# A graph network of two layers: the second chunk of layer 0 gathered in packed tiles

## What was changed

Chunk 1 is packed as the others are: 196 gathers and 220 steps, its index turned from steps to tiles with two transposes and two products, its ring slots loaded into registers. The ring of 32 goes on from chunk 0 to chunk 1. The short index ring, its refills, its gather loop and its tables (`ordered_tiles`, `ordered_tile_offsets`, `tile_counts`) are gone. The groups of 20 steps become one run of steps, and ScalarE's and GpSimd's hardware loops are written out. The chunk sizes become a list, which still holds 200 columns four times. The core of the diff:

```diff
-    READY = [(EP * CC + (P - 1) * NB) * (k + 1) // (NB * P) for k in range(NB)]
-    PACKED = (0, 2, 3)
+    def last_apart(s):
+        return s == NS - 1
+    def begins(s, k):
+        return EP * CCS[s] * k // (NB - 1 if last_apart(s) else NB)
+    def ends(s, k):
+        return TS[s] if k == NB - 1 else begins(s, k + 1) // P + k + 1
+    READY = [ends(CH - 1, k) for k in range(NB)]
...
             def gathers(s, table):
                 pool.wait_ge(s_index, s + 1)
-                for t in range(TG):
-                    g = nth(s) * TG + t
+                for t in range(TGS[s]):
+                    g = GS[s] + t
                     if t % RF == 0:
-                        if before_t < 0 and s == NS - 1:
-                            before_t, m = before_t + TG, s - 1
+                        if before_t < 0 and s not in (0, CH):
+                            before_t, m = before_t + TGS[s - 1], s - 1
                         if before_t >= 0:
-                            pool.wait_ge(s_msg, m * T + min(T - 1, before_t + NB - 1) + 1)
+                            pool.wait_ge(s_msg, MS[m] + min(TS[m] - 1, before_t + NB - 1) + 1)
...
-            packed_gathers(0, table0)
-            with pool.Fori(0, TI) as i:
-                for u in range(U):
-                    if u % RF == 0:
-                        pool.wait_ge(s_idx, i * (U // RF) + (u // RF + 1))
-                        pool.nop(nofuse=True)
-                    pool.indirect_dma_start(
-                        out=rows[:, u, :], out_offset=None, in_=table0[:, :],
-                        in_offset=bass.IndirectOffsetOnAxis(ap=idx_ring[:, u:u + 1], axis=0),
-                    ).then_inc(s_gather[u], 16)
+            for s in range(CH):
+                gathers(s, table0)
...
-            def refill(s, u, t):
-                nc.scalar.activation(idx_ring[:, u:u + RF], idx[s % 2][:, ds(t, RF)], ACT.Copy).then_inc(s_idx, 1)
...
             def phase(m):
-                sort = m + 1 < NS
-                feed(m, 0, sort, False)
-                with act.Fori(1, SI) as i:
-                    feed(m, i, sort, False)
-                feed(m, TI - 1, False, True)
+                for c in range(0, CCS[m + 1], G):
+                    sort_group(m + 1, c)
...
             def positions(s):
-                if s in PACKED:
-                    step(V.tensor_copy(key_hi[:, :], tile_i))
-                    step(V.tensor_scalar(rank_i, tmp_i[:, :], RANK_UNIT.bit_length() - 1, None, ALU.logical_shift_right))
-                    step(V.tensor_copy(row_f[:, :], rank_i))
-                    V.tensor_tensor(pos_t[s % 2][:, :], key_hi[:, :], row_f[:, :], ALU.add)
-                else:
-                    V.tensor_copy(pos_t[s % 2][:, :], tile_i)
+                step(V.tensor_copy(tile_f, tile_i))
+                step(V.tensor_scalar(rank_i, as_i, RANK_UNIT.bit_length() - 1, None, ALU.logical_shift_right))
+                step(V.tensor_copy(rank_f, rank_i))
+                V.tensor_tensor(own(pos_t[s % 2], s), tile_f, rank_f, ALU.add)
...
+            def next_side(m, t):
+                u = t - (TS[m] - ENDING)
+                s = m + 1
+                if u == BEHIND[s] + (3 if s < CH else 2):
+                    decode_index(s)
+                if u == (13 if s < CH else 9):
+                    turn_index(s)
+                if u == (14 if s < CH else 11):
+                    decode_local(s)
+                if u == (16 if s < CH else 13):
+                    tile_index(s)
...
                 if c == 52:
-                    ordered_tiles(1)
+                    begin_blocks(1)
                 if c == 62:
-                    ordered_tile_offsets(1)
+                    step_tiles(1)
...
-            def message(i, u):
-                pe.wait_ge(s_ohm, i * U + (u + 1 + T))
-                pe.wait_ge(s_gather[u], i * 16 + 16)
-                if u % 2 == 0:
-                    pe.wait_ge(s_acc, i * U + (u + 3 - RING + T))
-                TE.matmul(message_bank(1, i * U + u), oh_m[:, u % OR, :], rows[:, u, :],
-                          start=True, stop=True).then_inc(s_msg, 1)
...
             def step_message(m, t, slot):
-                u = t % U
-                pe.wait_ge(s_ohm, t + 1 + m * T)
-                if t == 0 or NEED[t] > NEED[t - 1]:
+                pe.wait_ge(s_ohm, MS[m] + t + 1)
+                if t == 0 or NEED[m][t] > NEED[m][t - 1]:
...
+                        u = t - (TS[m] - ENDING)
+                        if u == (11 if m + 1 < CH else 6):
+                            turn_index(m + 1)
+                        if u == (15 if m + 1 < CH else 10):
+                            tile_index(m + 1)
...
-            pe.wait_ge(s_decoded, CH)
             pe.wait_ge(s_w, 16 * (1 + KC))
-            sort_edges(CH, "open")
-            for i in range(TI):
-                def side(i, u):
-                    table_part(i * U + u)
-                    ranks(CH + 1, i, u)
-                    if i == TI - 1:
-                        turns(CH, u)
-                group(1, i, first=i == 0, last=i == TI - 1, sort=True, side=side)
+            phase(1, side=table_part)
```

More of the change, by code:

```diff
@@ L26, in gnn_kernel @@
     CH = 2
[L27 to L33, removed]
-    G = 5
+    CCS = (200, 200, 200, 200)
+    NS = len(CCS)
+    CC = max(CCS)
+    G = 5
+    OFF = [sum(CCS[0 if s < CH else CH:s]) for s in range(NS)]
+    TGS = [-(-EP * c // P) for c in CCS]
+    TS = [tg + NB - 1 for tg in TGS]
+    T, TG = max(TS), max(TGS)
+    MS = [sum(TS[:s]) for s in range(NS + 1)]
+    GS = [sum(TGS[:s]) for s in range(NS + 1)]
     FR = 4
@@ L41, in gnn_kernel, with at_step, columns_at, every @@
     RING = 4
-    BEHIND = (0, 8, 3, 3)
+    RR = 32
+    ENDING = 20
+    assert EP * EC == E and sum(CCS[:CH]) == EC == sum(CCS[CH:])
+    assert all(c % G == 0 and EP * c % P and tg % RF == 0 and t % LAG == 0 and P < t <= 2 * P and RR < tg < 256
+               for c, tg, t in zip(CCS, TGS, TS))
+    BEHIND = (0, 8, 3, 3)
+    def at_step(m, c):
+        return c * (TS[m] - ENDING) // CCS[m + 1]
+    def columns_at(m, t):
+        return [c for c in range(CCS[m + 1]) if at_step(m, c) == t]
+    def every(m):
+        return 4 if TS[m] > 190 else 2
+    def chain(m):
+        return every(m) * NB
+    def place_step(m, j):
+        first, last = chain(m) + 24, TS[m] - ENDING + 2
+        return first + j * (last - first) // (PAIRS - 1)
     TU = 5
-    SI = CC // U
-    assert SI * U == CC and SI == TI - 1 and 2 * TU * TU == SI * TU and NB == TU * TU
     SG = 8
@@ L53, in gnn_kernel @@
     CP = 125
-    CQ = CC - CP
+    CQ = CCS[0] - CP
     FIRST = [b * 9 // 2 for b in range(NB)]
     MORE = 75
-    assert CP % G == 0 and MORE % G == 0 and FIRST[-1] < CP
-    READY = [(EP * CC + (P - 1) * NB) * (k + 1) // (NB * P) for k in range(NB)]
-    TG = -(-EP * CC // P)
-    RR = 32
-    PACKED = (0, 2, 3)
[L69 to L74, removed]
+    assert CP % G == 0 and MORE % G == 0 and FIRST[-1] < CP and NB == TU * TU
+    def last_apart(s):
[4 more added lines that the diff above has]
+        return TS[s] if k == NB - 1 else begins(s, k + 1) // P + k + 1
+    ENDED = [ends(NS - 1, k) for k in range(NB)]
+    READY = [ends(CH - 1, k) for k in range(NB)]
+    NEED = [[t - min(k for k in range(NB) if t < ends(s, k)) for t in range(TS[s])] for s in range(NS)]
+    assert all(0 <= b - a <= 1 for n in NEED for a, b in zip(n, n[1:])) and all(n[-1] == tg - 1 for n, tg in zip(NEED, TGS))
     RANK_UNIT = 32768
@@ L83, in gnn_kernel @@
     HEAD = 18
+    HELD = 20
     NSF = (5, 5, 2, 2)
@@ L92, in gnn_kernel @@
     back_rows = scattered.rearrange("(p t) k -> p (t k)", p=P)
-    def nth(s):
-        return PACKED.index(s)
     def col0(s):
-        return CP + (s - 1) * CC if s else 0
+        return CP + sum(CCS[1:s]) if s else 0
     ctx = ExitStack()
@@ L188, in gnn_kernel @@
         ready_row = sb("ready_row", [1, NB], i32)
-        tile_off = [sb(f"tile_off{k}", [1, T], i32) for k in range(NS - 1)]
+        tile_off = [sb(f"tile_off{k}", [1, T], i32) for k in range(3)]
         order_row = sb("order_row", [NB, KP])
@@ L194, in gnn_kernel @@
         begin_end_i = sb("begin_end_i", [NB, 2], i32)
-        slot_off = [sb(f"slot_off{k}", [1, T], i32) for k in range(len(PACKED))]
+        slot_off = [sb(f"slot_off{k}", [1, T], i32) for k in range(3)]
         tile_col = sb("tile_col", [P, 2])
-        at_tile = [sb(f"at_tile{k}", [P, 2, TG]) for k in range(CH)]
+        at_tile = [sb(f"at_tile{k}", [P, 2, TG]) for k in range(2)]
         idx_T = sb("idx_T", [P, 2, P])
@@ L472, in _ @@
             for s in range(CH, NS):
-                packed_gathers(s, table1)
+                gathers(s, table1)
         @block.scalar
@@ L546, in _, with sort_group @@
                 table0_part(c)
-            def refill(s, u, t):
-                nc.scalar.activation(idx_ring[:, u:u + RF], idx[s % 2][:, ds(t, RF)], ACT.Copy).then_inc(s_idx, 1)
[L551 to L567, removed]
```

(226 more changed lines are left out.)

369 lines of the change are left out of this document (133 added, 236 removed).

## The program it belongs to

```python
h = jnp.maximum(_layernorm(x, axis=-1), 0.0)
# layer 0: edges go from src to dst, with weights
support = h @ L0_gnn_weight
x = x + jax.ops.segment_sum(support[src] * edge_weight[:, None], dst, num_segments=3125) + L0_gnn_bias
h = jnp.maximum(_layernorm(x, axis=-1), 0.0)
# layer 1: eight relations; gathered by (edge_type, dst), summed by src
xt = jnp.einsum('ni,rio->rno', h, L1_gnn_weight)
x = x + jax.nn.relu(jax.ops.segment_sum(xt[edge_type_8, dst], src, num_segments=3125) + L1_gnn_bias)
```

## Baseline

| | |
|---|---|
| time, median of 3 runs | 1273.19 us (1272.36 to 1273.23) |
| span of the profiled execution | 1270.2 us |
| busy PE / PEld / DVE / ACT / POOL | 1014.3 / 732.0 / 990.8 / 747.0 / 883.4 us |
| gathers, packed (L455) | 588, 971 ns mean |
| gathers of chunk 1 (L466) | 220, 981 ns mean |
| products, packed (L1323) | 1320 instructions, 459 ns mean |
| products of chunk 1 (L1304) | 440 instructions, 396 ns mean |
| refills of the short ring (L549) | 55, 226 ns mean |

### Its profile

One profiled execution on the slowest core, in us unless ns is written; L12 is line 12 of the kernel. 1 busy time (PEld: TensorE's weight loads), 2 busy tenths in 40 slices (PEclk: granted clock), 3 DMA queues, 4 the chain that ended last, 5 costly groups with the idle time before them and its releaser, 6 DMA issues.

```text
span 1270.2 us, 22991 instructions
## 1 busy us (share of the span) xinstructions
PE 1014.3 (80%) x5329; PEld 732.0 (58%) x5329; DVE 990.8 (78%) x3440; ACT 747.0 (59%) x1984; POOL 883.4 (70%) x897
## 2 busy tenths in 40 slices
PE   4488968897998579999999996777777776776665
PEld 3377847775777458777777774454444433433332
DVE  7999979999999997778878657767777655555554
ACT  4799639998899378876788546667667100000000
POOL 1687657777777777776667406777777777777775
PEclk7799979999899799999999998989999878778888
DMA  5011223333333536665556843333333333334433
GB/s 150 2 27 36 46 72 106 103 103 99 101 103 101 170 93 186 196 194 174 164 177 185 151 152 100 107 103 104 103 104 104 106 112 116 117 117 119 121 117 93
DMA packets 82260, 147.23 MB, mean 116 GB/s; under 512 B 17878, under 2 KB 56244, under 8 KB 82148
## 3 DMA queue, kind: packets, MB, share of 16 engines
q0 software_dynamic: 41248, 106.35, 31.2%
q1 hardware_dynamic: 40900, 39.55, 9.2%
HBM read 112.75 MB, written 32.99 MB: 115 GB/s over the span
## 4 chain that ended last, share of the span: by engine, by line
PE 35%; DVE 29%; POOL 11%; issue 10%; DMA 9%; ACT 4%; DVEq 1%; POOLq 0%; SPq 0%; ACTq 0%
POOL rows L455 11%; PE bank L1444 10%; PE bank L1323 10%; DMA rows<-table,idx 9%; DVE x_sb L935 7%; PE bank L1304 7%; DVE oh_m L920 5%; PE bank L1294 4%; DVE oh_t L870 4%; ACT oh_f L516 3%; DVE oh_p L858 2%; DVE oh_f L863 2%; DVE oh_m L923 1%; DVE pos_acc L721 1%; DVEq L927 1%
## 5 line engine op out<-in xcount | busy, mean ns | idle before, releaser
L455 POOL DMA_INDIRECT rows<-table,idx x588 | 571.2, 971 | 234.8 <-issue 155.1
L1323 PE MATMUL bank<-rows,oh_m 128*128 x1320 | 475.8, 459 | 167.0 <-DMA rows<-table,idx 58.1
L1323 PEld LDWEIGHTS bank<-rows,oh_m 128*128 128x128 f32 x1320 | 233.4, 214 | 304.2 <-issue 293.2
L935 DVE TENSOR_TENSOR x_sb<-x_sb,bank 128x256 f32 x880 | 364.2, 414 | 7.9 <-PE bank L1323 4.3
L1294 PE MATMUL bank<-oh_t,oh_f 125*128 125x220 bf16 x2425 | 345.5, 261 | 14.6 <-ACT oh_f L516 14.6
L516 ACT ACTIVATE oh_f<-oh_p,ew_part 125x128 bf16<-125x128 f16 x800 | 306.3, 692 | 39.7 <-DVE oh_p L858 38.5
L1294 PEld LDWEIGHTS bank<-oh_t,oh_f 125*128 125x128 f16 (+1 forms) x2425 | 261.2, 118 | 98.1 <-ACT oh_f L516 15.7
L516 ACT ACTIVATE oh_f<-oh_p,hi 125x128 f16<-125x128 f16 x400 | 270.0, 675 | 79.9 <-DVE oh_p L858 79.9
L466 POOL DMA_INDIRECT rows<-table,idx_ring x220 | 215.7, 981 | 83.0 <-issue 61.9
L516 ACT ACTIVATE oh_f<-oh_p,lo 125x128 f16<-125x128 f16 x400 | 271.5, 679 | 0.0
L870 DVE TENSOR_SCALAR oh_t<-iota_t,pos_t 125x220 bf16<-125x220 f16 x725 | 217.5, 314 | 68.5 <-PE bank L1323 44.7
(11 more groups left out here) (198 smaller groups left out, 729.6 us busy)
## 6 DMA issues: line engine op xcount, KB each, us to landing
table<-stage SPq DMA_DIRECT2D x100, 256.0 KB, 2.8
rows<-table,idx POOLq DMA_INDIRECT x588, 2.8
rows<-table,idx_ring POOLq DMA_INDIRECT x220, 3.0
table<-stage SPq DMA_DIRECT2D x25, 128.0 KB
x_sb<-in_x_dram SPq DMA_DIRECT2D x1, 3072.0 KB
out_dram<-rows SPq DMA_DIRECT2D x24, 128.0 KB
w_sb<-in_L_gnn_weight_dram SPq DMA_DIRECT2D x2, 1024.0 KB, 7.3
scattered<-pay,place POOLq DMA_INDIRECT x75, 2.6
```

Source lines behind the costliest of these rows:

```text
L455: pool.indirect_dma_start(out=ring_rows(s)[:, g % RR, :], out_offset=None, in_=table[:, :], in_offset=bass.IndirectOffsetOnAxis(ap=idx[s % ...
L935: V.tensor_tensor(acc[:, ds(off, D)], acc[:, ds(off, D)], message_bank(s, t), ALU.add).then_inc(s_acc, 1)
L1323: TE.matmul(message_bank(m, t), oh_m[:, u % OR, :], rows_flat[m][:, ds(slot, D)], start=True, stop=True).then_inc(s_msg, 1)
```

## Expected

The prediction took TensorE to bound the middle of the second chunk and VectorE the first chunk, where most added work lies. Its terms, +2 +1 +2 -1, gave about 4 us slower: 1277 us, range 1269 to 1285.

## Measured

Run time stayed within half a per cent, up by 0.3%.

The kernel after the change takes 1276.61 us (median of 9 runs, 1274.49 to 1278.59), the kernel before 1273.19 us on the same chip (9 runs, 1271.01 to 1274.72). The ratio is 1.003 with a 95% interval of 1.002 to 1.004: slower by 3.4 us. The profiled execution after spans 1273.9 us, the one before 1270.2 us. VectorE has 3454 instructions (3440 before), GpSimd is busy for 860.5 us (883.4), TensorE for 1032.3 us (1014.3).

A forecast was written before the change was run, and what follows sets the result against it.

The forecast's parts named there:

- Fewer gathers are worth nothing: Second chunk: the 24 gathers that fall away, about 1.27 us of GpSimd's time each, are given nothing.
- The turn of the index: Second chunk's index turned and multiplied into tiles: two copies, one copy more and a wait; 2 us added.
- a wait of 1.6 us: Part of the 2 us for turning the second chunk's index, like the wait the third chunk's turn already shows.
- Chunk 1's positions: Second chunk's positions: two conversions, a shift more and an addition, at 0.27 to 0.4 us each; 1 us added.
- The step tables in the first sort: Some ten short instructions during the first sort, where VectorE has little slack; about 2 us added.
- The register loads hide: Slot loads cost nothing, since twelve products ran in 2.77 us without a gap.
- One us given back by ScalarE: ScalarE loses the refills and their 40.3 us of waiting for products; 1 us given back.
- The rival: ScalarE runs ahead, TensorE loses some 10 us of idle time in chunk 1: about 1267 us; faster by over 0.2%: 0.18.

## Afterwards

### Why the prediction was right in its sum, by luck, and wrong in half of its terms

The forecast was 1277 us, about 4 us slower; the kernel took 1276.6 us, 3.4 us slower. The main cause is the work that packing adds around and inside the second chunk: with the turn of the index, the rank in the positions and the ring slots loaded into registers left out together, the packed kernel took 1272.04 us, 0.9991 (0.9982 to 1.0000) of the kernel before. Writing out the hardware loops is not the cause: done alone on the kernel before, it took 1273.09 us. The terms one by one, by stretches of the traces; each figure is a mean over the traces with or without the piece, and "unpacked" means the kernel before and the one with its loops written out:

- **Fewer gathers are worth nothing: right.** With 24 gathers put back the kernel took 1276.80 us. Chunk 1 hangs on TensorE, busy for 50.00 of 50 us in the middle of it, and GpSimd just waits: 38.6 us for products to free the ring.
- **The turn of the index, forecast at 2 us: right in kind, too large.** The stretch from chunk 0's sum of step 200 to chunk 1's first sum grows from 27.23 us (27.10 and 27.36 unpacked) to 27.85 us (four kernels with the turn), 0.6 us; in the two packed kernels without the turn it is 27.07 and 27.25. The forecast charged a wait of 1.6 us as well. In the timeline VectorE fills that wait with one-hot matrices and sums: the three copies begin with no idle time before them and take 0.48 + 0.36 = 0.84 us, which is enough for the whole price.
- **Chunk 1's positions, forecast at 1 us: right.** From chunk 0's index to its first sum it is 14.48 us in the two unpacked kernels and 15.53 in the five packed ones that keep the rank, 1.05 us; 14.29 in the one kernel without the rank, which leaves out the other two pieces as well.
- **The step tables in the first sort, forecast at 2 us: wrong.** From the first sort's first one-hot tile to the copy that finishes chunk 0's index takes 118.6 and 118.8 us in the unpacked kernels and 118.0 to 118.8 in the six packed ones. The forecast took VectorE's lack of slack from chunk 0 (226.7 of 230 us), but the tables are made earlier. There VectorE does 1.9 us more work, as forecast, and ScalarE is the engine that is never idle. The windows before and after the change (length, then busy time of PE, PEld, DVE, ACT and POOL with the number of instructions):

```profile
90.00:125.00 35.00, 30.86 (x265) 27.61 (x264) 31.83 (x97) 35.00 (x99) 26.51 (x22) 1.00 0.18 37
```

```profile
90.00:125.00 35.00, 31.86 (x271) 28.33 (x270) 33.77 (x108) 35.00 (x100) 26.52 (x22) 1.00 0.19 37
```

- **The register loads hide, forecast at 0: wrong by 1.5 us.** The forecast read this from twelve matrix instructions without a gap at the end of chunk 0, where TensorE is not what the stage waits for. In chunk 1 it is. The 180 steps from 20 to 200 take 250.2 us with loaded slots (four kernels) and 248.7 us with slots written into the program (two). The loads themselves do hide for the most part: each takes 0.33 us of TensorE's queue, 17 us for the 45 in this stretch. "Perfetto Trace Analysis" of the Trainium skill (Sequencer Loop) says that an engine's sequencer reads its instructions in turn, pushes those for the engine into a queue and starts control instructions itself. The trace agrees: it records the loads, 0.33 us each, as the sequencer's, while products already queued go on. What shows is in part the other control instruction, the one that stands ahead of every product with a loaded slot: after a stop TensorE starts again 0.19 us after the last wait and not 0.08, which makes some 0.8 of the 1.5 us. Where the rest lies is not settled.
- **One us given back by ScalarE: right in size, its cause not shown.** With fixed slots, the 180 steps take 248.7 us against 249.4 us in the unpacked kernels, 0.7 us less. Whether it comes from the refills, the gathers or the waits for gathers that TensorE no longer makes at every step was not told apart; 24 extra gathers added 0.25 us to these steps in one trace, about as much as traces of like kernels differ.
- **Missed: the last store.** From its issue to the end it takes 4.35 us in all six packed kernels and 3.91 in the two others, 0.4 us that no line of the diff accounts for.

The sum of what was measured is 1.05 + 0.6 + 1.5 - 0.7 + 0.4 = 2.9 us, inside the interval of the ratio (2.5 to 5.1 us). The remaining 0.5 us is not settled: the last sum follows the last gather after 5.9 us in the unpacked kernels and after 5.9 to 6.8 us in the packed ones, with no piece of the change that goes with it. So the forecast's sum came out by luck: 2 us for the first sort and 1.4 too many for the turn stood where the loaded slots, the last store and this scatter were missing.

The rival, 1267 us through ScalarE running ahead, needed TensorE's idle time in chunk 1 to go away. It stayed: from 452 to 740 us its products stand 10.0 us for VectorE's sums, against 11.1 before.

### What to carry to other kernels

Take the price of a small piece from the stage in which it will run, and ask what its engine still has queued when it comes. Here 17 us of register loads on the engine that set the pace hid behind products already queued, and an instruction between a wait and the next product showed, 0.1 us at a time. Table work that was feared for VectorE cost nothing: it ran where ScalarE, not VectorE, was never idle. Before saving work on an engine, look whether the engine that ends the stage ever waits for it; 24 gathers of 1.27 us of GpSimd's time were worth nothing here. When terms are near 1 us and a trace scatters by as much, compare short stretches that repeat over many kernels, not two totals.

### What the runs showed of the hardware that was not expected

The last store of 53 rows, the same in size and place in the program, took 0.44 us longer to the end in every packed kernel. The issues of the last two stores, before (span 1270.2 us) and after (span 1273.9 us):

```profile
1265.60 0.34 SPq L407 DMA_DIRECT2D out_dram<-rows  x1
1266.28 0.30 SPq L409 DMA_DIRECT2D out_dram<-rows  x1
```

```profile
1268.90 0.34 SPq L430 DMA_DIRECT2D out_dram<-rows  x1
1269.58 0.30 SPq L432 DMA_DIRECT2D out_dram<-rows  x1
```

TensorE's granted clock in chunk 3, whose instructions the change leaves alone, was 0.81 and 0.82 in the traces of the two unpacked kernels and 0.73 to 0.77 in those of the six packed ones. The windows before, after, and with the added work left out:

```profile
1020.00:1260.00 240.00, 170.70 (x430) 88.93 (x429) 134.19 (x449) 0.00 (x0) 181.91 (x191) 0.81 0.40 117
```

```profile
1020.00:1260.00 240.00, 181.54 (x428) 95.37 (x428) 133.00 (x448) 0.00 (x0) 182.07 (x191) 0.75 0.41 117
```

```profile
1020.00:1260.00 240.00, 181.68 (x429) 92.46 (x428) 133.21 (x446) 0.00 (x0) 181.41 (x191) 0.76 0.41 117
```

TensorE is busy 11 us longer for the same products, at a clock that is more often at 1.2 GHz, and GpSimd's gathers, which set the pace there, are not: 181.91, 182.07 and 181.41 us. Most of TensorE's growth in busy time from 1014.3 to 1032.3 us lies here and costs nothing, as the third kernel shows, which has the low clock and is no slower than the kernel before. That packing lowers the clock is not shown: the mean clock of the whole execution, known for every run, is 0.897 to 0.926 in the nine of the kernel after (mean 0.915) and 0.898 to 0.932 in 55 of the kernel before (means 0.915 and 0.912 on two chips). Why the traces differ was not found.
